# Eight-core macaron block, first expert stage: gates ahead of the split of z on VectorE, and the downs of the unsplit experts between their ups

## The chip, the cores and the metric

The kernel runs on the 8 cores of one Trainium2 chip. Each core works on one sequence of the batch by itself and holds all the weights; the cores exchange nothing. The metric is the device time of the slowest core, in microseconds (us). Times inside a core are counted from that core's own first instruction.

## The reference

One macaron block over x of 8 sequences x 256 tokens x 128 features, in float32:

```python
x = x + 0.5 * ffn(layernorm(x))
x = x + retrieval(layernorm(x))     # causal, decayed scores, no softmax
x = x + 0.5 * ffn(layernorm(x))     # the same weights again

def ffn(x):
    a = softmax((x @ Wq + bq) @ (x @ Wk + bk).T * scale) @ (x @ Wv + bv) @ Wo + bo
    z = x + a
    gates = softmax(z @ Wg + bg)                  # 8 experts, all used
    h = relu(z @ W1[e] + b1[e])                   # 128 -> 512, each expert
    y = sum_e gates[e] * (h @ W2[e] + b2[e])      # 512 -> 128
    return z + y
```

## The kernel before, in words

The core keeps activations transposed: 128 features on the partitions, 256 tokens on the free axis. The program goes through two phases `k` (the two feed-forward halves); between them stands the retrieval. A phase has an attention (`attention`), then an expert stage, then a `fold`.

**The expert stage** works on 16 pairs `p` of 128-wide slices of the hidden dimension, two pairs for each expert (`e = p // 2`). For each pair, TensorE computes an *up* (`up`, lines 370 to 379, into one of four PSUM banks), ScalarE applies bias and ReLU (`relu`, line 544), and TensorE computes a *down* (`down`, lines 381 to 412), which accumulates over the two pairs of an expert. VectorE multiplies the result with the expert's gate and adds it up (`gate`, `add`, lines 716 and 729).

A product in float32 is either *whole* (one float32 matmul, which shows as two records) or *split*: both operands are divided into a high part `hi` in the type float32r and a remainder `lo`, and three float32r products are summed (lines 359, 360, 365 and 407, 408, 411). In the first phase, pairs 0 to 3 and pair 15 are whole (`MODE`, lines 52 and 53), the others split. A split pair needs:

- `zhi` and `zlo`, the split of z: a cast and a subtraction on VectorE (`split_z`, lines 664 to 668);
- `whi` and `wlo`, the split of the weights of its expert: a cast on ScalarE (`cast_w_hi`, line 501) and a subtraction on GpSimd (`split_w_lo`, line 851), twice for each expert, for W1 and W2;
- `hhi` and `hlo`, the split of the ReLU's result: a cast on ScalarE (line 551), for pairs 4, 5 and 6 on VectorE (line 679), and a subtraction on VectorE (line 686).

**The order is written out by hand**, one program for each engine, joined by semaphores. On TensorE the loop of lines 483 to 491 issues the up of pair p and then the down of pair p - 4 (`LAG`); behind up 0 come the logits of the gates (line 417), and behind up 3 (`GATES_T_AT`) the transpose of the gates (line 423), which waits for `gts`:

```python
                for p in range(NPAIR + LAG):
                    if p < NPAIR:
                        up(k, p)
                    if k == 0 and p == 0:
                        logits(k)
                    if p == GATES_T_AT[k]:
                        gates_T(k)
                    if p >= LAG:
                        down(k, p - LAG)
```

VectorE goes through `gate_shift` (lines 691 to 696, which ends in `lsh`), then `split_z` and `residual` (line 672, `facc`), then `gate_sum` (lines 701 and 703) and `gate_norm` (line 707, `gts`); ScalarE makes `lex` of `lsh` in between (line 555). ScalarE's loop of lines 570 to 584 does for each pair the relu, for most the `hhi`, behind pair `GATES_EVAC_AT` the copy of the transposed gates into SBUF (line 559), and the casts of weights that `CASTS_AT` gives for that pair.

SyncE's queue holds the loads of experts 0 to 6 at the start. Then it waits for the copy of the gates, stores them to DRAM (line 261), waits for that, loads them again as two broadcasts to all partitions (line 265), and only then issues the load of expert 7 (line 268) and that of the decay shapes (line 269). ScalarE's casts of expert 7 wait for this load (`w_in[7]`). So does GpSimd, ahead of two casting DMAs of experts 0 and 1 for the second phase (line 842).

Of the kernel before, what the change touches and what calls it, by code (L numbers as in the profile page):

```python
# [20 lines left out]
NPAIR = NE * DQ // PAIR  # L21
# [3 lines left out]
SCALE = float(P) ** -0.5  # L25

LAG = 4
NU = 4
NH = 6
WARM = 15  # L30
# [11 lines left out]
NR = len(RETRIEVED)  # L42


GATES_T_AT = (3, 4)
GATES_EVAC_AT = (2, 2)
GATE_AT = (8, 9, 10, 11, 12, 14)
GATE_HALVES = 2

# [1 line left out]
WHOLE_UP = 4  # L51
# [8 lines left out]

W_HALF = PAIR * P
CASTS_FIRST = ((2, 0), (2, 1))
CASTS_AT = {0: ((3, 0),), 1: ((3, 1),), 2: ((4, 0), (4, 1)), 3: ((5, 0),), 4: ((5, 1),),
            5: ((6, 0),), 6: ((6, 1),), 9: ((7, 0),), 10: ((7, 1),)}
DMA_CASTS = (0, 1)
LOADS_FIRST = 7
DPOW_AT = 11
# [2 lines left out]
def macaron(nc, x, experts, attn_weights, params, identity, decay_shapes, out, gate_rows):  # L70
    ctx = ExitStack()
    with ctx:
# [3 lines left out]
        def bank(name):  # L76
            return ctx.enter_context(nc.psum_tensor(name, [P, 512], F32))
# [70 lines left out]

        up_ps = [bank(f"up_ps{i}") for i in range(NU)]
        down_ps = [bank(f"down_ps{i}") for i in range(4)]  # L150
# [53 lines left out]
        def tile(t):  # L204
            return slice(t * P, (t + 1) * P)

        def pair_bank(k, p):
            return up_ps[(NPAIR * k + p) % NU]

        def slot(k, p):  # L210

            return SPLITS.index((k, p)) % NH

        def kept(k, p):

            return hF[:, KEPT.index((k, p)) % NF, :]

        def hi_of(k, p):

            if (k, p) in HIS_ACT:  # L220
                return hi_act_done, HIS_ACT.index((k, p)) + 1
            return hi_vec_done, HIS_DVE.index((k, p)) + 1

        def lo_of(k, p):

            return lo_done, SPLITS.index((k, p)) + 1
# [17 lines left out]
        def bank_free(k, p):  # L244

            G = NPAIR * k + p - NU
            if G < 0:
# [28 lines left out]
        def _(pe):  # L276
# [72 lines left out]
            def up_high(k, p, i):  # L349

                e, d = p // PPE, (p % PPE) * PAIR + i
                if k == 0 and d == 0:
                    pe.wait_ge(w1hi_done[e], 1)
                if d == 0 and (k == 0 or e in DMA_CASTS):
                    pe.wait_ge(w1lo_done[e], 1)
                if i == 0:
                    pe.wait_ge(*bank_free(k, p))
                dst = pair_bank(k, p)[:, i * SEQ:(i + 1) * SEQ]
                pe.matmul(dst, w1lo[:, e, tile(d)], zhi[:, :], start=True, stop=False)  # L359
                pe.matmul(dst, w1hi[:, e, tile(d)], zhi[:, :], start=False, stop=False)  # L360
# [9 lines left out]
            def up(k, p):  # L370
                if k == 0 and p < WHOLE_UP:
                    up_whole(k, p)
                    return
                if k == 0 and p == WHOLE_UP:
                    pe.wait_ge(zlo_done, 1)
                for i in range(PAIR):
                    if k == 0 or p >= PPE or i > 0:
                        up_high(k, p, i)
                    up_low(k, p, i)

            def down(k, p):
                e = p // PPE
                if p % PPE == 0:

                    if e >= 4:
                        pe.wait_ge(sum_done, (NE - 2) * k + e - 3)
                    if e == 3:

                        pe.wait_ge(gT_done, k + 1)
                dst = down_ps[e % 4][:, 0:SEQ]  # L390
                if MODE[k][p] == WHOLE:
                    pe.wait_ge(relu_done, PAIR * (NPAIR * k + p + 1))
                    for i in range(PAIR):
                        d = (p % PPE) * PAIR + i
                        last = pe.matmul(dst, wraw[:, e, 1, tile(d)], kept(k, p)[:, i * SEQ:(i + 1) * SEQ],  # L395
                                         start=(d == 0), stop=(d == DQ - 1))
                else:
                    if p % PPE == 0:
                        if k == 0:
                            pe.wait_ge(w2hi_done[e], 1)  # L400
                        if k == 0 or e in DMA_CASTS:
                            pe.wait_ge(w2lo_done[e], 1)
                    pe.wait_ge(*hi_of(k, p))
                    for i in range(PAIR):
                        d = (p % PPE) * PAIR + i
                        cols = slice(i * SEQ, (i + 1) * SEQ)
                        pe.matmul(dst, w2lo[:, e, tile(d)], hhi[:, slot(k, p), cols], start=(d == 0), stop=False)  # L407
                        pe.matmul(dst, w2hi[:, e, tile(d)], hhi[:, slot(k, p), cols], start=False, stop=False)  # L408
                        if i == 0:
                            pe.wait_ge(*lo_of(k, p))  # L410
                        last = pe.matmul(dst, w2hi[:, e, tile(d)], hlo[:, slot(k, p), cols], start=False, stop=(d == DQ - 1))  # L411
                last.then_inc(down_ready, 1)

            def logits(k):
                for t in range(TL):
                    pe.wait_ge(z_done, TL * k + t + 1)
                    last = pe.matmul(side[1][:, t * NE:(t + 1) * NE], zF[:, tile(t)], wg, start=True, stop=True)
                last.then_inc(lg_ready, 1)

            def gates_T(k):  # L420
                pe.wait_ge(gts_done, k + 1)
                for t in range(TL):
                    last = pe.transpose(side[1][0:NE, tile(t)], gts[:, t, :], ident)
                last.then_inc(gT_ready, 1)
# [49 lines left out]
            for k in range(PHASES):  # L474
                attention(k)

                if k:
                    pe.wait_ge(zhi_done, 1 + TL)
                    for p in range(PPE):
                        up_high(k, p, 0)  # L480
                    logits(k)
                    pe.wait_ge(zlo_done, k + 1)
                for p in range(NPAIR + LAG):
                    if p < NPAIR:
                        up(k, p)
                    if k == 0 and p == 0:
                        logits(k)
                    if p == GATES_T_AT[k]:
                        gates_T(k)
                    if p >= LAG:  # L490
                        down(k, p - LAG)
                fold(k)
                if k == 0:
                    retrieval()

        @block.scalar
        def _(act):
# [67 lines left out]
            for k in range(PHASES):  # L565
# [4 lines left out]
                for p in range(NPAIR):  # L570
# [3 lines left out]
                    if (k, p) in HIS_ACT:  # L574
                        hi(k, p)
                    if p == GATES_EVAC_AT[k]:
                        gates_T(k)
                    if k == 0:
                        for e, n in CASTS_AT.get(p, ()):
                            cast_w_hi(e, n)  # L580
# [19 lines left out]
        def _(dve):  # L600
# [63 lines left out]
            def split_z():  # L664
                dve.wait_ge(z_done, TL)
                dve.tensor_copy(zhi[:, :], zF[:, :]).then_inc(zhi_done, 1)
                dve.wait_ge(zhi_done, 1)
                dve.tensor_tensor(zlo[:, :], zF[:, :], zhi[:, :].bitcast(F32), ALU.subtract).then_inc(zlo_done, 1)  # L668
# [30 lines left out]
            def gate_sum(k):  # L699
                dve.wait_ge(lex_done, k + 1)  # L700
                dve.tensor_reduce(lsm[:, :], lex[:, :, :], AX_X, ALU.add).then_inc(lsm_done, 1)
                dve.wait_ge(lsm_done, k + 1)
                dve.reciprocal(lrc[:, :], lsm[:, :]).then_inc(lrc_done, 1)

            def gate_norm(k):
                dve.wait_ge(lrc_done, k + 1)
                dve.tensor_tensor(gts[:, :, :], lex[:, :, :], lrc[:, :].unsqueeze(2).to_broadcast([P, TL, NE]),
                                  ALU.mult).then_inc(gts_done, 1)
# [96 lines left out]
            for k in range(PHASES):  # L805
                if k:
                    normalise(2)
                    attention(1)
                gate_shift(k)
                if k == 0:  # L810
                    split_z()
                    residual()
                for p in range(NPAIR):
                    if p == 0:
                        gate_sum(k)
                    if (k, p) in HIS_DVE:
                        hi(k, p)
                    if (k, p) in SPLITS:
                        lo(k, p)
                    for e in range(NE - 2):  # L820
                        if p == GATE_AT[e]:
                            gate(k, e)
                            add(k, e)
                    if p == 0:
                        gate_norm(k)
                gate(k, NE - 2)
                add(k, NE - 2)
                finish(k)
                if k == 0:
                    retrieval()  # L830
# [92 lines left out]
```

## Time and profile before

| what | us |
|---|---|
| runs, median (lowest to highest) | 84.07 (84.06 to 84.38) |
| the profiled execution, its own time | 84.45 |
| its slowest core (5), first to last instruction | 82.7 |
| its other cores | 79.3 to 82.1 |
| core 5: TensorE matmul busy | 75.4 (91%) |
| core 5: VectorE, ScalarE, GpSimd busy | 55.2, 52.7, 25.5 |

In the views, PE is TensorE's matmuls, PEld its weight loads, DVE VectorE, ACT ScalarE, POOL GpSimd and SP SyncE; an engine with a q is its sequencer, which issues DMAs. A row of a timeline gives the start, the time to the end of the last of its instructions, engine, line, operation, output<-inputs, shapes, the count, and in brackets the idle time ahead of it with the one that ended it. `L423` is line 423. "Granted clock" is TensorE's clock as a share of 2.4 GHz.

### The profile page before, as it was taken

The numbers are of one execution on the slowest core, as the hardware profiler recorded it, in microseconds if no ns is written. First come the engines' busy times: TensorE is split into PE (matmuls) and PEld (weight loads), VectorE is DVE, ScalarE is ACT, GpSimd is POOL, SyncE is SP. The second block draws the span as 40 slices with busy tenths as digits, with TensorE's granted clock in tenths as the row PEclk, the third lists the DMA queues.
The fourth block names the chain that finished last, engine by engine and source line by source line (L and its number), as shares of the span: only waits on it lengthen the run. The fifth ranks groups of instructions, "written<-read, shape, count | busy, mean of one in ns | idle before, by whom it ended". The sixth has DMA issues, their size and how long they took to land.

```text
span 82.7 us, 1580 instructions; the slowest of 8 cores (79.3 to 82.7 us)
## 1 busy us (share of the span) xinstructions
PE 75.4 (91%) x549; PEld 71.2 (86%) x549; DVE 55.2 (67%) x148; ACT 52.7 (64%) x131; POOL 25.5 (31%) x30
## 2 busy tenths in 40 slices
PE   4999999906999999999999969999999999999980
PEld 4998979605899999999998949899999999999950
DVE  1446734992088658797979836653858589999960
ACT  2435636964996999999306034714999999998000
POOL 1051003992999619499903120000000000000000
PEclk9999999999579999999999999999999999999999
DMA  1979999820099974910000000000003910000001
GB/s 11 269 180 198 311 319 327 317 81 8 4 61 198 394 298 83 392 48 0 0 0 0 0 0 0 0 8 0 0 4 131 319 65 0 0 0 0 4 0 63
DMA packets 2919, 8.46 MB, mean 102 GB/s; under 512 B 464, under 2 KB 864, under 8 KB 2912
## 3 DMA queue, kind: packets, MB, share of 16 engines
q1 hardware_dynamic: 2336, 7.23, 30.2%
q0 software_dynamic: 288, 1.05, 4.0%
q10 hardware_dynamic: 288, 0.09, 0.4%
q8 instruction: 4, 0.07, 0.3%
q14 instruction: 3, 0.02, 0.1%
HBM read 8.22 MB, written 0.15 MB: 101 GB/s over the span
## 4 chain that ended last, share of the span: by engine, by line
PE 79%; DVE 11%; issue 4%; POOLq 1%; POOL 1%; ACT 1%
PE up_ps L359 9%; PE up_ps L365 8%; PE up_ps L360 8%; PE down_ps L395 8%; PE down_ps L407 8%; PE down_ps L408 7%; PE down_ps L411 7%; PE up_ps L280 7%; PE down_ps L305 2%; DVE facc L672 2%; DVE zlo L668 2%; PE down_ps L318 1%; PE up_ps L346 1%; PE down_ps L326 1%; PE up_ps L326 1%
## 5 line engine op out<-in xcount | busy, mean ns | idle before, releaser
L851 POOL TENSOR_TENSOR wlo<-wraw,whi 128x512 fp32r<-128x512 f32 (+1 forms) x16 | 20.0, 1279 | 9.7 <-ACT whi L501 8.6
L544 ACT ACTIVATE hF<-up_ps,pcol 128x256 f32<-128x256 f32 x42 | 17.1, 469 | 2.8 <-PE up_ps L365 2.8
L359 PE MATMUL up_ps<-zhi,wlo 128*128 128x256 f32 x56 | 17.0, 305 | 0.0
L360 PE MATMUL up_ps<-zhi,whi 128*128 128x256 f32 x56 | 15.9, 285 | 0.0
L365 PE MATMUL up_ps<-zlo,whi 128*128 128x256 f32 x56 | 15.8, 286 | 0.0
L407 PE MATMUL down_ps<-hhi,wlo 128*128 128x256 f32 x52 | 14.7, 283 | 0.0
L408 PE MATMUL down_ps<-hhi,whi 128*128 128x256 f32 x52 | 14.6, 281 | 0.0
L411 PE MATMUL down_ps<-hlo,whi 128*128 128x256 f32 x52 | 14.6, 280 | 0.0
L280 PE MATMUL up_ps<-zeros 128*128 128x256 f32 x59 | 11.3, 336 | 1.2 <-DVE zeros L788 1.2
L686 DVE TENSOR_TENSOR hlo<-hF,hhi 128x512 fp32r<-128x512 f32 x15 | 10.3, 689 | 3.0 <-ACT hhi L551 2.6
L359 PEld LDWEIGHTS up_ps<-zhi,wlo 128*128 128x128 f32 x56 | 10.8, 193 | 0.4
L360 PEld LDWEIGHTS up_ps<-zhi,whi 128*128 128x128 f32 x56 | 10.8, 193 | 0.2
L365 PEld LDWEIGHTS up_ps<-zlo,whi 128*128 128x128 f32 x56 | 10.7, 193 | 0.0
L280 PEld LDWEIGHTS up_ps<-zeros 128*128 128x128 f32 x59 | 9.3, 230 | 1.2 <-DVE zeros L788 1.2
L407 PEld LDWEIGHTS down_ps<-hhi,wlo 128*128 128x128 f32 x52 | 9.8, 188 | 0.0
L408 PEld LDWEIGHTS down_ps<-hhi,whi 128*128 128x128 f32 x52 | 9.8, 188 | 0.0
L411 PEld LDWEIGHTS down_ps<-hlo,whi 128*128 128x128 f32 x52 | 9.8, 188 | 0.0
L686 DVE TENSOR_TENSOR hlo<-up_ps,hhi 128x512 fp32r<-128x512 f32 x11 | 7.6, 688 | 3.1 <-ACT hhi L551 2.2
L544 ACT ACTIVATE up_ps<-up_ps,pcol 128x256 f32<-128x256 f32 x22 | 8.9, 442 | 0.8 <-PE up_ps L365 0.7
L501 ACT CAST whi<-wraw 128x512 fp32r<-128x512 f32 (+1 forms) x12 | 6.9, 594 | 1.5 <-DMA wraw<-experts 1.5
L395 PE MATMUL down_ps<-hF,wraw 128*128 128x256 f32 x24 | 7.2, 432 | 0.0
L551 ACT CAST hhi<-hF 128x512 fp32r<-128x512 f32 x11 | 6.8, 622 | 0.3
(133 smaller groups left out, 117.5 us busy)
## 6 DMA issues: line engine op xcount, KB each, us to landing
wraw<-experts SPq DMA_DIRECT2D x8, 512.0 KB, 10.8
gbc<-gate_rows SPq DMA_DIRECT2D x4, 512.0 KB, 5.5
whi<-experts POOLq DMA_DIRECT2D x2, 512.0 KB, 4.6
shp<-decay_shapes SPq DMA_DIRECT2D x1, 384.0 KB, 8.5
wattn<-attn_weights SPq DMA_DIRECT2D x1, 260.0 KB, 3.0
xs<-x_rows SPq DMA_DIRECT2D x1, 128.0 KB, 2.5
out_rows<-xs SPq DMA_DIRECT2D x1, 128.0 KB, 1.7
ident_t<-identity ACTq DMA_DIRECT2D x1, 64.0 KB, 2.7
```

Source lines behind the costliest of these rows:

```text
L280: pe.matmul(up_ps[2][:, 0:SEQ], zeros[:, 0:P], zeros[:, :], start=True, stop=True)
L359: pe.matmul(dst, w1lo[:, e, tile(d)], zhi[:, :], start=True, stop=False)
L360: pe.matmul(dst, w1hi[:, e, tile(d)], zhi[:, :], start=False, stop=False)
L365: last = pe.matmul(pair_bank(k, p)[:, i * SEQ:(i + 1) * SEQ], w1hi[:, e, tile(d)], zlo[:, :], start=False, stop=True)
L395: last = pe.matmul(dst, wraw[:, e, 1, tile(d)], kept(k, p)[:, i * SEQ:(i + 1) * SEQ], start=(d == 0), stop=(d == DQ - 1))
L407: pe.matmul(dst, w2lo[:, e, tile(d)], hhi[:, slot(k, p), cols], start=(d == 0), stop=False)
L408: pe.matmul(dst, w2hi[:, e, tile(d)], hhi[:, slot(k, p), cols], start=False, stop=False)
L411: last = pe.matmul(dst, w2hi[:, e, tile(d)], hlo[:, slot(k, p), cols], start=False, stop=(d == DQ - 1))
L501: act.copy(whi[:, e, n, cols], wraw[:, e, n, cols]).then_inc((w1hi_done, w2hi_done)[n][e], 1)
L544: act.activation(h, up, ACT.Relu, bias=pcol[:, COL_B1 + n:COL_B1 + n + 1]).then_inc(relu_done, 1)
L686: dve.tensor_tensor(hlo[:, slot(k, p), :], h, hhi[:, slot(k, p), :].bitcast(F32), ALU.subtract).then_inc(lo_done, 1)
L851: pool.tensor_tensor(wlo[:, e, n, cols], wraw[:, e, n, cols], whi[:, e, n, cols].bitcast(F32), ALU.subtract).then_inc((w1lo_done, w2lo_don ...
```

## The change

It touches the first phase. On VectorE, `gate_sum` and `gate_norm` come ahead of `split_z` and `residual`. On TensorE, the downs of pairs 0 to 3 are issued two pairs behind their ups, the transpose of the gates ahead of up 4, and the split pairs' downs three pairs behind their ups instead of four. On ScalarE, the copy of the gates comes behind pair 3 instead of pair 2, and the casts of experts 5 and 7 come one pair earlier in part. The second phase keeps its order; there the change only moves the same calls in the text.

```diff
--- before.py
+++ after.py
@@ -25,6 +25,8 @@
 SCALE = float(P) ** -0.5
 
 LAG = 4
+FIRST_LAG = 3
+WHOLE_LAG = 2
 NU = 4
 NH = 6
 WARM = 15
@@ -42,8 +44,8 @@
 NR = len(RETRIEVED)
 
 
-GATES_T_AT = (3, 4)
-GATES_EVAC_AT = (2, 2)
+GATES_T_AT = 4
+GATES_EVAC_AT = (3, 2)
 GATE_AT = (8, 9, 10, 11, 12, 14)
 GATE_HALVES = 2
 
@@ -60,8 +62,8 @@
 
 W_HALF = PAIR * P
 CASTS_FIRST = ((2, 0), (2, 1))
-CASTS_AT = {0: ((3, 0),), 1: ((3, 1),), 2: ((4, 0), (4, 1)), 3: ((5, 0),), 4: ((5, 1),),
-            5: ((6, 0),), 6: ((6, 1),), 9: ((7, 0),), 10: ((7, 1),)}
+CASTS_AT = {0: ((3, 0),), 1: ((3, 1),), 2: ((4, 0), (4, 1)), 3: ((5, 0), (5, 1)),
+            5: ((6, 0),), 6: ((6, 1),), 8: ((7, 0),), 9: ((7, 1),)}
 DMA_CASTS = (0, 1)
 LOADS_FIRST = 7
 DPOW_AT = 11
@@ -480,15 +482,28 @@
                         up_high(k, p, 0)
                     logits(k)
                     pe.wait_ge(zlo_done, k + 1)
-                for p in range(NPAIR + LAG):
-                    if p < NPAIR:
+                    for p in range(NPAIR + LAG):
+                        if p < NPAIR:
+                            up(k, p)
+                        if p == GATES_T_AT:
+                            gates_T(k)
+                        if p >= LAG:
+                            down(k, p - LAG)
+                else:
+                    up(k, 0)
+                    logits(k)
+                    up(k, 1)
+                    for p in range(WHOLE_LAG, WHOLE_UP + WHOLE_LAG):
+                        if p == GATES_T_AT:
+                            gates_T(k)
                         up(k, p)
-                    if k == 0 and p == 0:
-                        logits(k)
-                    if p == GATES_T_AT[k]:
-                        gates_T(k)
-                    if p >= LAG:
-                        down(k, p - LAG)
+                        down(k, p - WHOLE_LAG)
+                    for p in range(WHOLE_UP + WHOLE_LAG, WHOLE_UP + FIRST_LAG):
+                        up(k, p)
+                    for p in range(WHOLE_UP + FIRST_LAG, NPAIR + FIRST_LAG):
+                        if p < NPAIR:
+                            up(k, p)
+                        down(k, p - FIRST_LAG)
                 fold(k)
                 if k == 0:
                     retrieval()
@@ -808,10 +823,12 @@
                     attention(1)
                 gate_shift(k)
                 if k == 0:
+                    gate_sum(k)
+                    gate_norm(k)
                     split_z()
                     residual()
                 for p in range(NPAIR):
-                    if p == 0:
+                    if k and p == 0:
                         gate_sum(k)
                     if (k, p) in HIS_DVE:
                         hi(k, p)
@@ -821,7 +838,7 @@
                         if p == GATE_AT[e]:
                             gate(k, e)
                             add(k, e)
-                    if p == 0:
+                    if k and p == 0:
                         gate_norm(k)
                 gate(k, NE - 2)
                 add(k, NE - 2)
```

The new order on TensorE in the first phase is: up 0, logits, up 1, up 2, down 0, up 3, down 1, transpose of the gates, up 4, down 2, up 5, down 3, up 6, up 7, down 4, up 8, down 5 and so on to up 15, down 12, and then downs 13, 14 and 15.

## Rows read from the trace of the kernel before

**Rows 1.** The cores of the profiled execution: span and mean granted clock.
```profile
core 0: 80.8 us, clock 1.000
...
core 2: 80.6 us, clock 1.000
...
core 4: 79.6 us, clock 1.000
core 5: 82.7 us, clock 0.979
```

**Rows 2.** The chain that ended last, core 5: start, us, what.
```profile
18.37 0.85 DVE gts L707
```

**Rows 3.** Timeline of TensorE on core 5, from 12 us on.
```profile
13.64 2.84 PE L346 MATMUL up_ps<-zF,wraw 128*128 128x256 f32 x12
19.27 0.38 PE L423 MATMUL down_ps<-ident_t,gts 128*8 128x128 f32 x2 [2.79 <-DVE gts L707]
...
25.03 1.03 PE L395 MATMUL down_ps<-hF,wraw 128*128 128x256 f32 x4
...
40.91 1.03 PE L395 MATMUL down_ps<-hF,wraw 128*128 128x256 f32 x4
```

**Rows 4.** Windows of core 5: length, busy us (instructions) of each engine, clock, DMA share, GB/s.
```profile
20.20:24.20 4.00, 4.00 (x17) 3.50 (x16) 1.13 (x2) 4.00 (x11) 3.55 (x3) 0.57 0.44 23
```

**Rows 5.** Timeline of VectorE on core 5.
```profile
14.23 0.80 DVE L696 TENSOR_TENSOR lsh<-lg,nlmx 128x16 f32<-128x16 f32 x1
14.95 0.28 DVE L666 CAST zhi<-zF 128x256 fp32r<-128x256 f32 x1
15.27 1.38 DVE L668 TENSOR_TENSOR zlo<-zF,zhi 128x256 fp32r<-128x256 f32 x1
16.57 1.49 DVE L672 TENSOR_TENSOR facc<-zF,x2T 128x256 f32<-128x256 f32 x1
```

**Rows 6.** Timeline of GpSimd on core 5.
```profile
13.73 5.46 POOL L851 TENSOR_TENSOR wlo<-wraw,whi 128x512 fp32r<-128x512 f32 x4 [7.13 <-ACT whi L501]
...
30.73 1.28 POOL L842 DMA_DIRECT2D whi<-experts  x2 [2.62 <-DMA wraw<-experts]
```

**Rows 7.** Timeline of ScalarE on core 5.
```profile
19.69 0.36 ACT L559 COPY gT<-down_ps 8x256 f32<-8x256 f32 x1 [1.91 <-PE down_ps L423]
...
31.11 0.62 ACT L501 CAST whi<-wraw 128x512 fp32r<-128x512 f32 x1
...
37.77 0.82 ACT L544 ACTIVATE up_ps<-up_ps,pcol 128x256 f32<-128x256 f32 x2
38.62 0.59 ACT L551 CAST hhi<-up_ps 128x512 fp32r<-128x512 f32 x1
39.10 0.85 ACT L544 ACTIVATE hF<-up_ps,pcol 128x256 f32<-128x256 f32 x2
```

**Rows 8.** Timeline of SyncE's queue on core 5.
```profile
22.36 0.43 SPq L268 DMA_DIRECT2D wraw<-experts  x1
```

**Rows 9.** Timeline of VectorE on core 5, the split of pair 14.
```profile
39.31 0.69 DVE L686 TENSOR_TENSOR hlo<-up_ps,hhi 128x512 fp32r<-128x512 f32 x1 [0.52 <-ACT hhi L551]
```

**Rows 10.** Timelines of core 4: TensorE, ScalarE and GpSimd.
```profile
17.55 0.38 PE L423 MATMUL down_ps<-ident_t,gts 128*8 128x128 f32 x2 [1.10 <-DVE gts L707]
...
17.96 0.36 ACT L559 COPY gT<-down_ps 8x256 f32<-8x256 f32 x1
...
26.64 1.28 POOL L842 DMA_DIRECT2D whi<-experts  x2 [0.21 <-issue]
```

**Rows 11.** Timelines of core 2: ScalarE and GpSimd.
```profile
18.47 0.36 ACT L559 COPY gT<-down_ps 8x256 f32<-8x256 f32 x1
...
29.49 1.28 POOL L842 DMA_DIRECT2D whi<-experts  x2 [2.54 <-DMA wraw<-experts]
```

**Rows 12.** Timelines of core 3: ScalarE and GpSimd.
```profile
18.41 0.36 ACT L559 COPY gT<-down_ps 8x256 f32<-8x256 f32 x1
...
28.74 1.28 POOL L842 DMA_DIRECT2D whi<-experts  x2 [1.88 <-DMA wraw<-experts]
```

## The prediction

> **What bounds the kernel now.** The metric is the slowest of eight cores, so I read the view of the cores first [rows 1]: core 5 decides with 82.7 us, the others end up to 3.1 us earlier. The profiled execution took 84.45 us, about 1.8 more than that span; the median of the runs is 84.07, 0.38 lower. Each core's times count from its own first instruction. I work with differences of the slowest span and put them on the median. The measurement can tell 0.5% (0.42 us) from nothing.
>
> Next the chain of waits of core 5. TensorE leads nearly all of it, with one hole in the first expert stage: VectorE's gates (`gts`) [rows 2]. On TensorE [rows 3] the three whole ups start at 13.64 and take 2.84; then it is idle for 2.79 until the transpose of the gates at 19.27. Behind the idle time the granted clock falls: 0.57 over 20.2 to 24.2 [rows 4], between the levels 1.2 and 2.4 GHz, which costs 4 x 0.43 = 1.7 us.
>
> Why is `gts` late? VectorE's instructions with two SBUF inputs stretch [rows 5]: `lsh` with 16 columns takes 0.80, `zlo` 1.38. GpSimd runs four weight splits back to back, 5.46 for four, 1.37 each, so with ends near 15.1, 16.5, 17.8 and 19.2 [rows 6]. `lsh`, `zlo`, `facc` and `gts` end at 15.03, 16.65, 18.06 and 19.22: each waited for GpSimd's current instruction.
>
> **The change part by part, core 5.**
> *Gates first.* The sum and reciprocal of the gates, 0.2 us each, come right behind `lex`; `gts` then takes the boundary near 16.4 instead of 19.2. `zlo` gets the next, 17.9, and `facc` 19.3, over 8 us ahead of its first reader. So the gates gain 2.8 us and the split of z loses 1.3.
> *Downs among the ups.* A whole pair costs TensorE about 0.86 (1.03 busy with the tail of the last [rows 3]). Ups 1 to 3 (2.56 without the tail) and downs 0 and 1 (1.71) end at 13.64 + 4.27 = 17.9. The relus that the downs need are done: ScalarE idles 1.91 ahead of 19.69 [rows 7], so relu 2 ended at 17.78, and relu 1 a cast and a relu pair earlier, near 16.4, before down 1 at 17.05. Gates and `zlo` are ready, so up 4 starts at 18.1. Before, transpose at 19.27 with both downs still to come: gain 1.37 + 1.71, plus 1.7 of clock, 4.8 us. Lag 3 instead of 4 issues one down earlier in each place and adds no matmul.
> *The copy of the gates on ScalarE.* It moves behind relu 3, so two casts of expert 4 and one relu pair come first. By busy times 0.62 + 0.62 + 0.82 = 2.06 [rows 7], less 0.1 of overlap each, about 1.73. Before, ScalarE had idled 1.91 there; the copy goes from 19.69 to 19.4 or 19.8: unmoved.
> *The casts of expert 7* go from behind pair 9 to behind pair 8. They wait for the last load of weights, which SyncE issues only behind the copy of the gates, its store and two broadcasts, at 22.36 [rows 8]. GpSimd waits for the same landing, until 30.73 [rows 6]; ScalarE came to its cast at 31.11 [rows 7], just after it. This is where the gain goes. From the copy, ScalarE now has four casts, five relu pairs and two `hhi` casts to do: 0.36 + 4 x 0.62 + 5 x 0.82 + 2 x 0.59 = 8.1 by busy times, less overlap 7.2. It stands at the cast from 26.6 to 27.5. The load has become earlier by 0.3 at most, with the copy: 30.4. It waits 3 to 4 us, and behind it in its queue are relu 9 and everything after; TensorE stops at down 9, VectorE at its `hlo`.
>
> *The sum from that landing.* Call the time when the cast can start L. Before, from cast to `hhi` of pair 14 took 38.62 - 31.11 = 7.51. Pair 9 now comes behind the cast too: one pair is 39.10 - 37.77 = 1.33 [rows 7]. `hlo` of pair 14 starts 0.69 after `hhi` and takes 0.69 [rows 9]; the rest of down 14 takes about 0.5; from the start of down 15, 40.91, to the end of the span is 41.8 [rows 1, 3]. So span = L + 7.51 + 1.33 + 0.69 + 0.69 + 0.5 + 41.8 = **L + 52.5**. Before, without the 1.33 and from 31.11, this gives down 15 at 40.5 against 40.91: ScalarE was 0.4 off the path. Core 5: 30.4 + 52.5 = 82.9, +0.2. The 4.8 us on TensorE are hidden by a wait.
>
> *The other cores* lose. On core 4 [rows 10] TensorE was idle only 1.10 ahead of the transpose, without a fall of the clock, and ScalarE did not wait ahead of its copy at 17.96; there the copy moves by the full 1.73, and with it store, broadcasts and load. The load was usable at 26.64 or sooner. Core 4: at least 26.64 + 1.73 + 52.5 = 80.9, against 79.56. Core 2 [rows 11]: copy at 18.47, landing seen at 29.49; moved by 1.73, L = 31.2, span 83.7 against 80.6. Core 3 [rows 12]: 28.74 + 1.73 = 30.5, span 83.0.
>
> *The unknown is the time from copy to landing* once all cores ask at other times. Before it was 11.0 on cores 2 and 5, 10.3 on core 3, at most 8.7 on core 4. Core 2 issued together with core 3 and had 11.0; core 4 issued some 1.8 ahead of core 5 and had 8.7. In the new kernel the copies stand at 19.4 (core 5), 19.7 (4), 20.1 (3) and 20.2 (2), all close together, so the early start of core 4 is gone. With both bounds on core 2: 20.2 + 8.7 = 28.9 gives 81.4, 20.2 + 11.0 gives 83.7. I take 10.5, nearest to cores 2, 3 and 5, which asked beside others: L = 30.7, slowest span 83.2, +0.5. On the median: 84.07 + 0.5 = **84.6 us**.
>
> The Trainium skill (HBM Reference, Specifications) says that two cores of a pair share the bandwidth of their HBM domain. If cores 4 and 5 are one, core 4's shorter wait and core 5's longer one agree with it. By the rule alone they would meet at some 9.8 and end near 82.0, while 2 and 3, which already shared, would stay at 83.7 and 83.0; the sum would be 85.1.
>
> **Rivals.**
> *The landing becomes quicker (faster).* For: on core 5 the load took 8.4 us from issue (22.36 to 30.73), and part of it ran against earlier requests of others; if the demands spread, 9.0 from copy is possible. Against: the pair of cores that asked together had 10.3 and 11.0. Price: L = 29.2 on core 2, span 81.7, so -1.0 and 83.1 us. It decides from a delay under 9.6 on every core. If the landing were ahead of ScalarE everywhere, TensorE would bound: core 5 at 82.7 - 4.8 = 77.9 or a little more, and core 0, which has no fall of the clock and gains little, 80.6 of its 80.8 [rows 1]: 82.0 us.
> *An exact trade (no change).* Delays of 9.6 to 10.4 on the last core: spans of 82.3 to 83.1, 83.7 to 84.5 us. The 4.8 us of core 5 go into the wait, the others rise to where it was.
> *The clock falls behind the new wait (slower still).* TensorE would stop at down 9 for about 1.5 to 2.5 us; it fell after 2.79 idle, not after 1.10. If it falls, matmuls at half rate for some 4 us cost up to 1.7, of which the 1.3 per pair that ScalarE sets anyway cover half: 85.5 us.
> *`zhi` is blocked.* Before, the copy of z took 0.28 right behind `lsh` [rows 5], so I let it follow `gts` as freely. If it has to wait for a split, `zlo` comes 1.4 later, near 19.3, and up 4 at 19.4. Where the load decides, this lies ahead of a wait of 3 us and costs nothing; only where it does not, 1.2 us: 83.2 instead of 82.0. The Trainium skill (SBUF — State Buffer, Who interferes with whom) has a rule for this: a VectorE copy in a two-port mode is shut out for the whole of a GpSimd instruction that came first. By the rule up 4 starts at 19.4, by the row at 18.1.
>
> **How the numbers follow.** The forecast has 0.37 and the clock's rival 0.08, together slower by over 0.5%: 0.45. The exact trade: 0.30. Quicker landing: 0.25, of which 0.04 for full hiding, half of it with a late `zhi`. The range leaves out full hiding and the worst of the clock's case: low 83.2 (delay near 9.1), high 85.5 (delay 11.0 and a core that starts late, or a partial fall of the clock).
>
> **What would show it.** Right, if after the change: `gts` ends near 16.4 on core 5 and TensorE has no idle time over 0.5 at the transpose; the clock stays full at 20 to 24; ScalarE has an idle time of 2 to 4 us ahead of the cast of expert 7 with the load as its releaser, and TensorE one at down 9 near 30; the gates' copy on core 2 is near 20.2; cores that were quick have grown by 1.5 to 3 us. Wrong, if ScalarE does not wait there or under 1 us (the load landed before 28); then the faster case holds. If the fast cores have not grown, the step on the moved copy fails.

## The result: slower, and more so than forecast

| | before | changed |
|---|---|---|
| runs, median (lowest to highest), us | 84.06 (83.96 to 84.38) | 85.81 (85.50 to 86.24) |
| ratio to before, 95% interval | | 1.020 (1.014 to 1.027) |
| the profiled execution, its own time | 84.45 | 85.50 |
| its cores, shortest to longest span | 79.3 to 82.7 | 80.4 to 83.7 |

A second measurement on another chip gave 1.020 (1.011 to 1.029), experiment 5. So the change costs 2.0%; 84.6 was forecast, with 83.2 to 85.5. The ratios here and below leave out executions over 1.5% above the fastest of their kernel, or with one half of the chip slower at a lower clock, while the medians in the text are over all of them.

The view of the cores of the changed kernel, which answers to [rows 1]:

```profile
core 0: 80.5 us, clock 1.000
core 1: 82.7 us, clock 0.996
core 2: 83.4 us, clock 0.997
core 3: 81.3 us, clock 0.997
core 4: 83.7 us, clock 1.000
core 5: 80.4 us, clock 1.000
core 6: 82.0 us, clock 0.998
core 7: 81.2 us, clock 0.996
```

In this execution no core stands at 0.979 any more; in each of the other three runs one to three cores do (0.979 or 0.98). The chain that ended last, core 4 (start, length, what), from 19 us on, cut:

```profile
19.11 1.03 ACT whi L516 x2
...
20.88 0.22 ACT gT L574
21.11 1.30 DMA gate_rows<-gT
...
23.29 7.64 DMA wraw<-experts
30.96 0.62 ACT whi L516
...
39.78 0.59 ACT hhi L566
40.47 0.70 DVE hlo L701
```

Before, this stretch was TensorE's nearly throughout. Now the chain goes from ScalarE's casts of expert 4 over the copy of the gates, their store and the load of expert 7 (7.64 us behind its issue) to the cast of expert 7, and stays with ScalarE to the end of the stage. The timeline of ScalarE on core 4 shows the wait, to be held against [rows 7]:

```profile
20.74 0.34 ACT L574 COPY gT<-down_ps 8x256 f32<-8x256 f32 x1
...
30.96 0.62 ACT L516 CAST whi<-wraw 128x512 fp32r<-128x512 f32 x1 [2.97 <-DMA wraw<-experts]
```

The bracket is the idle time and its releaser: 2.97 us, the load. It is the same on core 2, which starts its work earlier:

```profile
30.66 0.62 ACT L516 CAST whi<-wraw 128x512 fp32r<-128x512 f32 x1 [3.51 <-DMA wraw<-experts]
```

TensorE pays for it, in its timeline on core 4:

```profile
13.99 1.13 PE L348 MATMUL up_ps<-zF,wraw 128*128 128x128 f32 x8
...
19.73 0.38 PE L425 MATMUL down_ps<-ident_t,gts 128*8 128x128 f32 x2
...
32.96 0.38 PE L409 MATMUL down_ps<-hhi,wlo 128*128 128x256 f32 x1 [1.24 <-ACT hhi L566]
33.69 0.39 PE L413 MATMUL down_ps<-hlo,whi 128*128 128x256 f32 x1 [0.22 <-DVE hlo L701]
```

The idle time ahead of the transpose [rows 3] is gone, and one ahead of down 9 has come. The first row is the one that the prediction overlooked: core 4 starts its first up at 13.99, the other seven cores at 11.94 to 12.57. A core that starts its first up near 14 is called a late core below.

On VectorE the gates came first as meant. Its timeline on core 4:

```profile
17.05 0.17 DVE L722 TENSOR_TENSOR gts<-lex,lrc 128x16 f32<-128x16 f32 x1
17.14 0.28 DVE L681 CAST zhi<-zF 128x256 fp32r<-128x256 f32 x1
17.46 1.38 DVE L683 TENSOR_TENSOR zlo<-zF,zhi 128x256 fp32r<-128x256 f32 x1
```

`gts` ends at 17.22, but TensorE transposes it at 19.73: ups and downs stand between. In this kernel that delay costs nothing yet: the copy has no bracket on any core, so ScalarE came to it only after the transpose was there.

### The profile page after: what moved, and what is told of

It is laid out like the page before. It is cut to its first block, busy times and chain, and to the rows that moved or that the text cites. A ratio compares the mean times of both kernels' runs of the same rounds, so it can differ in the third digit from the quotient of the medians.

```text
span 83.7 us, 1580 instructions; the slowest of 8 cores (80.4 to 83.7 us)
## 1 busy us (share of the span) xinstructions
PE 76.2 (91%) x549; PEld 71.1 (85%) x549; DVE 54.9 (66%) x148; ACT 52.4 (63%) x131; POOL 25.4 (30%) x30
## 3 DMA queue, kind: packets, MB, share of 16 engines
q0 software_dynamic: 288, 1.05, 4.0%
## 4 chain that ended last, share of the span: by engine, by line
PE 48%; DMA 16%; ACT 15%; DVE 8%; issue 6%; SPq 1%; POOLq 1%; POOL 1%; DVEq 0%; ACTq 0%
DMA wraw<-experts 9%; PE down_ps L413 5%; DMA wattn<-attn_weights 5%; PE up_ps L361 5%; ACT up_ps L559 5%; PE up_ps L367 5%; PE down_ps L410 5%; PE down_ps L409 5%; PE up_ps L362 5%; ACT whi L516 3%; ACT hF L559 3%; PE down_ps L397 2%; PE up_ps L282 2%; DVE ex L664 2%; DVE hlo L701 2%
## 5 line engine op out<-in xcount | busy, mean ns | idle before, releaser
L361 PE MATMUL up_ps<-zhi,wlo 128*128 128x256 f32 x56 | 16.2, 290 | 0.0
L413 PE MATMUL down_ps<-hlo,whi 128*128 128x256 f32 x52 | 15.1, 290 | 1.2 <-DVE hlo L701 1.1
L701 DVE TENSOR_TENSOR hlo<-hF,hhi 128x512 fp32r<-128x512 f32 x15 | 10.2, 689 | 3.0 <-ACT hhi L566 2.5
L362 PEld LDWEIGHTS up_ps<-zhi,whi 128*128 128x128 f32 x56 | 10.5, 188 | 0.1
L367 PEld LDWEIGHTS up_ps<-zlo,whi 128*128 128x128 f32 x56 | 10.5, 188 | 0.0
L731 DVE SCALAR_TENSOR_TENSOR down_ps<-down_ps,pcol,gbc 128x256 f32<-128x256 f32 x14 | 6.8, 483 | 0.0
## 6 DMA issues: line engine op xcount, KB each, us to landing
wraw<-experts SPq DMA_DIRECT2D x8, 512.0 KB, 10.2
```

The costliest lines, as they stand in the source:

```text
L367: last = pe.matmul(pair_bank(k, p)[:, i * SEQ:(i + 1) * SEQ], w1hi[:, e, tile(d)], zlo[:, :], start=False, stop=True)
L701: dve.tensor_tensor(hlo[:, slot(k, p), :], h, hhi[:, slot(k, p), :].bitcast(F32), ALU.subtract).then_inc(lo_done, 1)
```

## The experiments

All ratios are to the kernel before, run on the same chip at the same time, with 95% intervals. A point is 1% of the time of the kernel before.

**1. The casts of expert 7 back behind pairs 9 and 10.**
```diff
-            5: ((6, 0),), 6: ((6, 1),), 8: ((7, 0),), 9: ((7, 1),)}
+            5: ((6, 0),), 6: ((6, 1),), 9: ((7, 0),), 10: ((7, 1),)}
```


> The change with one part undone: ScalarE's casts of expert 7 behind pairs 9 and 10 again, all else as changed. Theory (the wait for the load of expert 7 sets the end of the stage): ScalarE does relu and hhi of pair 9 (1.33 us by the trace of before) ahead of the wait, so the chain from the landing is 1.33 shorter on every core: 84.5 us (84.2 to 84.8), about 1.3 below the changed kernel; ScalarE still idles ahead of the cast, 1.3 us less than in the changed kernel (3.0 on its slowest core). Rival (the new order on TensorE or the later zlo costs the time, the wait only fills slack): the change's 85.8 stays within 0.3. Second rival (the landing is so late that only its time counts and the work ahead of it does not): also 85.8.


Measured: 84.43 us, ratio 1.000 (0.994 to 1.005), so 2.0 points below the change; both rivals fall. On its core 2, ScalarE starts the cast at 30.45 after 1.93 of idle time and the span is 81.9: span = L + 51.4, against L + 52.7 on core 2 of the changed kernel (30.66 and 83.4). The difference is the one pair, 1.3 us. Both cores start at 12.4.

**2. The copy of the gates back behind pair 2.**
```diff
-GATES_EVAC_AT = (3, 2)
+GATES_EVAC_AT = (2, 2)
```


> The change with another part undone: ScalarE copies the transposed gates behind pair 2 again, ahead of the casts of expert 4 and of relu 3. Theory: the copy starts at 18.1 to 18.5 instead of 18.6 to 20.7, the store, the broadcasts and the load of expert 7 follow it, and on the slowest cores the landing comes 1.0 to 1.7 us sooner: 84.5 us (84.1 to 85.0). Rival (landings are set by what all cores ask of the memory together, not by when a core asks): the delay from copy to landing grows by what the copy gains and the time stays at 85.6 to 85.9. If the TensorE order costs the time: 85.8 too, with landings sooner.


Measured: 84.77 us, ratio 1.003 (0.999 to 1.008): 1.7 points below the change, but the ratio rests on seven of its ten runs. The other three took 85.38, 85.80 and 86.17, and the one of 85.80 is the one with a trace. In it the copy waits 0.3 to 1.3 us for the transpose on every core. Its late cores 1 and 3 copy at 20.31 and 20.25, at most 0.8 sooner than the late cores of the changed kernel, wait 1.67 and 2.07 for the load and end at 83.7 and 84.0, like those of the changed kernel (83.6 to 84.4, see experiment 5). So the gain stands in the seven runs alone, and that it comes from a landing 1.0 to 1.7 us sooner on the slowest core, as the theory had it, is not shown.

**3. The load of expert 7 at the start.**
```diff
-            for e in range(LOADS_FIRST):
+            for e in range(NE):
                 sp.dma_start(wraw[:, e, :, :], experts[:, e, :, :]).then_inc(w_in[e], 16)
...
-                    for e in range(LOADS_FIRST, NE):
-                        sp.dma_start(wraw[:, e, :, :], experts[:, e, :, :]).then_inc(w_in[e], 16)
```


> The changed kernel with the load of expert 7 issued at the start behind those of experts 0 to 6, instead of behind the copy of the gates, its store and the broadcasts. Theory: ScalarE never idles ahead of the cast of expert 7, TensorE has no idle time at down 9, and the stage is bound by TensorE: down 15 three or more us sooner, slowest core 80.5 to 81.2, 82.5 us (82.0 to 83.0), below before (84.06). Rival (the wait is not what costs): 85 or more. Third way (the eighth load slows the seven others, which are on the path at the start of the stage): ScalarE's first cast of weights starts later and some of the gain goes, 83 to 84.


Measured: 82.06 us, ratio 0.975 (0.968 to 0.982). One transfer issued elsewhere takes 4.5 points off the changed kernel and makes it faster than before. Even a core that starts late no longer waits; ScalarE's timeline on core 4 (first up at 13.90) has no bracket at the cast of expert 7:

```profile
27.80 0.62 ACT L514 CAST whi<-wraw 128x512 fp32r<-128x512 f32 x1
```

I had expected that TensorE would bound now; it does not. On core 3, 72% of the chain from 18 to 40 us is ScalarE's, half of that in the relus of `up_ps` (the line is cut by the view):

```profile
by line: ACT up_ps L557 36.9%; ACT whi L514 18.6%; issue 11.8%; ACT hhi L564 8.6%; ACT hF L557 5.0%; PE down_ps L395 3.9%; DVE hlo L699 3.2%; PE down_ps L430 3.1%; ACT dpow L597 2.8%; PE down_ps L411 2.3%; DVE stats L773 1.4%; PE down_ps L4
```

**4. The gates alone moved, in the kernel before.**
```diff
                 if k == 0:
+                    gate_sum(k)
+                    gate_norm(k)
                     split_z()
                     residual()
                 for p in range(NPAIR):
-                    if p == 0:
+                    if k and p == 0:
                         gate_sum(k)
...
-                    if p == 0:
+                    if k and p == 0:
                         gate_norm(k)
```


> The kernel before with one part of the change alone: sum, reciprocal and product of the gates ahead of the split of z on VectorE. TensorE's order, the place of the copy and the casts stay. Theory: gts ends near 16.4 also on the cores where GpSimd never pauses; up 4 there waits for zlo, 17.9, instead of the transpose at 19.3; two short idle times take the place of a long one, so the clock stays full; together 1.3 + 1.7 us on those cores, and their load of expert 7 is asked for about 1.5 us sooner. Cores that were quick gain nothing. The slowest is then one of those or a core that starts late, near 81: 82.6 us (82.2 to 83.2). Rival (the split of z takes over as the wait and the clock falls as before): 83.8 to 84.1, no change.


Measured: 83.19 us, ratio 0.987 (0.977 to 0.997), just inside the forecast. This part is good by itself. TensorE's timeline on core 0:

```profile
16.71 0.38 PE L423 MATMUL down_ps<-ident_t,gts 128*8 128x128 f32 x2
18.32 0.39 PE L359 MATMUL up_ps<-zhi,wlo 128*128 128x256 f32 x1 [1.23 <-DVE zlo L668]
```

TensorE now waits 1.23 for `zlo`, and no core's mean clock is under 0.996 in this execution; one core of another run has 0.979. The transpose comes at 16.71, 1.4 sooner than on core 2 of the changed kernel (18.13), which starts about as early.

**5. The change again**, with the next three.


> The changed kernel once more, for a comparison on the chip of the three below. Theory: 85.8 us again (85.5 to 86.2), slowest core 83.5 to 84.5 by L + 52.5 with L at 31 to 32. If the 85.8 was a matter of that chip or hour: 84.5 to 85.3.


Measured: 86.07 us, ratio 1.020 (1.011 to 1.029). Its cores:

```profile
core 0: 84.2 us, clock 1.000
core 1: 80.8 us, clock 1.000
...
core 3: 84.0 us, clock 1.000
core 4: 83.6 us, clock 1.000
core 5: 84.4 us, clock 0.980
core 6: 83.2 us, clock 1.000
```

Cores 0, 3, 4 and 5 issue their first up at 14.0 to 14.25; core 1 at 12.65, and it ends about 3 us sooner. All eight cores have spans of L + 52.7 to 52.8: core 5 has its cast at 31.64 and ends at 84.4, core 1 at 28.08 and 80.8:

```profile
31.64 0.62 ACT L516 CAST whi<-wraw 128x512 fp32r<-128x512 f32 x1 [3.40 <-DMA wraw<-experts]
```

Core 5 also has a low clock, and here it stands behind the new wait: TensorE idles 1.67 ahead of down 9 at 33.64, and in the view of windows (as [rows 4]) the clock over the next stretch is 0.57:

```profile
34.00:38.00 4.00, 3.78 (x20) 3.64 (x19) 3.35 (x8) 3.90 (x10) 2.28 (x3) 0.57 0.88 260
```

It costs nothing. Core 0 idles 1.71 at the same place, keeps the full clock and takes as long from L to the end: 84.2 - 31.43 is 52.8, as is 84.4 - 31.64. ScalarE sets the pace there.

**6. Gates first and load 7 at the start, TensorE and ScalarE in the order of before** (the edits of 3 and 4).


> The kernel before with the gates ahead of the split of z and with the load of expert 7 at the start; TensorE's order, the copy and the casts as before. It differs from the changed kernel with the early load (82.06) by TensorE's order with ScalarE's places alone. Theory: the downs among the ups fill the 0.5 to 1.2 us that TensorE idles for zlo when only the gates move, and that is all that they are worth: 82.9 us (82.6 to 83.2), 0.5 to 1.1 above 82.06. Rival (the order on TensorE is worth nothing, since ScalarE's queue bounds the stage behind it): 82.1. Second rival (the order costs time by itself): under 81.8.


Measured: 82.97 us over four runs; the ratio, 0.972 (0.963 to 0.981), rests on two of them (81.53 and 82.06). By it the rival held: without a wait for the load, the downs among the ups are worth nothing that can be measured (0.972 against 0.975). The traced execution agrees: TensorE idles 0.9 to 1.8 for `zlo` on seven cores, and yet the slowest ends at 80.3, against 80.6 in experiment 3. But in the other two runs (83.88 and 84.07) the slowest cores have a clock of 0.979 and end at 82.1 and 82.3. Nothing of the kind came in the four runs of experiment 3, and no trace shows where that clock fell, so whether TensorE's order guards against it stays open.

**7. Both undone** (the edits of 1 and 2).


> The changed kernel with both undone, the casts of expert 7 behind pairs 9 and 10 and the copy of the gates behind pair 2; gates first and TensorE's new order are kept. Alone the two gave 1.4 and 1.0 us. Theory: both act on the same wait, one shortens what follows it, the other brings it forward, so they add as long as ScalarE still waits: 83.5 us (83.1 to 84.0). Rival (they overlap: with one undone little of the wait is left for the other): 84.2 or more. If it comes below 83.2, TensorE's order is worth more than nothing even with the load behind the gates.


Measured: 84.37 us, ratio 1.001 (0.997 to 1.006). The theory fell: the two do not add, the rival held. With them undone the only differences from experiment 4 are TensorE's order and the place of a cast of expert 5, and that is 1.5 points worse. ScalarE's timeline on core 4, a late core (14.10), says why:

```profile
20.25 0.36 ACT L574 COPY gT<-down_ps 8x256 f32<-8x256 f32 x1 [1.05 <-PE down_ps L425]
...
30.98 0.62 ACT L516 CAST whi<-wraw 128x512 fp32r<-128x512 f32 x1 [0.42 <-DMA wraw<-experts]
```

The copy has its early place, but ScalarE waits 1.05 ahead of it for the transpose (L425), which TensorE issues behind downs 0 and 1. The late core of experiment 4, core 2 (14.16), has both 1.1 sooner:

```profile
19.17 0.35 ACT L559 COPY gT<-down_ps 8x256 f32<-8x256 f32 x1
...
29.88 0.62 ACT L501 CAST whi<-wraw 128x512 fp32r<-128x512 f32 x1 [0.42 <-DMA wraw<-experts]
```

It ends at 81.3, against 82.5.

**8. The casts of expert 7 behind pairs 10 and 11**, else the change.
```diff
-            5: ((6, 0),), 6: ((6, 1),), 8: ((7, 0),), 9: ((7, 1),)}
+            5: ((6, 0),), 6: ((6, 1),), 10: ((7, 0),), 11: ((7, 1),)}
```


> The changed kernel with the casts of expert 7 one pair later again than in the kernel before, behind pairs 10 and 11, the load and the copy where the change has them. Theory: another 1.33 us of ScalarE's work comes ahead of the wait, so L + 49.9 gives 81.3 for L = 31.4, where TensorE bounds about as much: 83.3 us (82.9 to 83.8), 1.1 below the kernel with the casts behind pair 9. Rival (up 14, which needs the split of expert 7's weights, becomes late instead): TensorE idles at up 14, 84.2 or more.


Measured: 83.46 us, ratio 0.990 (0.986 to 0.994), as the theory said. The landing is as late as ever; more of ScalarE's work stands ahead of the wait. On its core 3, a late one, the cast starts at 31.49 after only 0.68 of idle time, and the span is 81.6, L + 50.1 where L + 49.9 was forecast.

**9. Experiment 7 with the transpose ahead of up 3 and down 1.**
```diff
                     for p in range(WHOLE_LAG, WHOLE_UP + WHOLE_LAG):
-                        if p == GATES_T_AT:
+                        if p == GATES_T_AT - 1:
                             gates_T(k)
```


> The kernel with both undone (84.37), and with the transpose of the gates issued ahead of up 3 and down 1 on TensorE instead of behind them. Theory: TensorE's new order costs what it delays the transpose: with the gates alone moved it was issued at 16.3 to 16.7, with the downs among the ups at 18.1, and the copy, the store and the load of expert 7 follow it. Now the transpose comes at 16.4, the copy behind relu 2 at 17.2 to 17.7 instead of 18.3, the load 0.6 to 1.0 sooner: 83.7 us (83.4 to 84.0). Rival (the landing does not follow the copy): 84.4.


Measured: 82.86 us, ratio 0.978 (0.972 to 0.984): 2.3 points from the place of two small transposes, more than expected (83.7). On core 3, which starts late (14.19), TensorE and ScalarE:

```profile
18.20 0.38 PE L425 MATMUL down_ps<-ident_t,gts 128*8 128x128 f32 x2
```
```profile
19.16 0.34 ACT L574 COPY gT<-down_ps 8x256 f32<-8x256 f32 x1
...
29.50 0.62 ACT L516 CAST whi<-wraw 128x512 fp32r<-128x512 f32 x1
```

Against core 4 of experiment 7 the transpose is 1.6 sooner, the copy 1.1, the cast 1.5, and there is no wait on this core.

**10. Load 7 at the start alone**, in the kernel before (the edit of 3).


> The kernel before with nothing changed but the load of expert 7 at the start. Theory: the slowest cores of before were bound by the late gates and the fall of the clock behind TensorE's idle time, and their ScalarE hardly waited for the load (0 to 0.6 us); they stay near 82.3 us, so 83.9 us (83.6 to 84.3), no change, and some cores still show a clock of 0.98. Rival (the load was the bound of before too, and is the whole gain of the kernels with the early load, 82.0): 82.0 to 83.0. If the eighth load harms the first seven: over 84.5.


Measured: 84.32 us, ratio 0.995 (0.992 to 0.999). Nearly nothing, as expected: on core 0 of its profile (clock 0.979, 82.0 us) TensorE still waits for the gates, by the view of waits (us in all, times, longest):

```profile
PE down_ps L421 <- DVE gts L705: 2.2, 1, 2.2
```

**11. Experiment 3 with the `hhi` of pair 13 on VectorE.**
```diff
-HI_ON_DVE = ((4, 5, 6), (1, 4, 7, 10))
+HI_ON_DVE = ((4, 5, 6, 13), (1, 4, 7, 10))
```


> The changed kernel with the load of expert 7 at the start (82.06), and the cast to hhi of pair 13 on VectorE instead of ScalarE. Theory: with no wait for the load, ScalarE's own work bounds the stage; its queue is without idle time from 18 to 36 us on core 3 of that run, and TensorE and VectorE wait for it. One cast less gives 0.4 to 0.5 us: 81.6 us (81.3 to 81.9). Rival (VectorE, which has the hlo casts and the gates there, takes the wait over): 82.0 to 82.3.


Measured: 83.02 us, ratio 0.981 (0.973 to 0.988). No gain over 0.975; the theory, which asked for 0.97, fell. In the chain of its core 7, VectorE's gate stands ahead of the cast, and `hlo` behind it, as the rival had it:

```profile
35.64 0.49 DVE down_ps L729
...
36.50 0.69 DVE hhi L692
...
37.28 0.70 DVE hlo L699
```

**12. Experiment 9 with load 7 at the start.**


> The kernel with the transpose earlier and both undone (82.86, ratio 0.978), and the load of expert 7 at the start. Theory: with the load behind the gates, the places of transpose, copy and casts were worth 3 us together; with the load at the start nothing waits for them, and they are worth nothing beyond what the early load alone gave to the changed kernel: ratio 0.972 to 0.977 to the kernel before, 82.0 us if that is 84.3, within 0.3 of the changed kernel with the early load (0.9748). Rival (the places matter by themselves, so the gains add): ratio under 0.965, 81.3 us or less.


Measured: 82.10 us, ratio 0.976 (0.969 to 0.983). The gains do not add, as the theory of the wait says. Experiments 3, 6, 9 and 12 stand at 0.972 to 0.978 with intervals that overlap; which of them is best can't be told.

## Why the prediction was wrong

**Most of the mechanism came as forecast.** `gts` stood ahead of the split; TensorE had no idle time at the transpose; the clock was full at 20 to 24 on all eight cores; ScalarE idled 1.4 to 3.5 us ahead of the cast of expert 7, with the load as releaser; TensorE idled at down 9; the copy on core 2 was at 19.95 (20.2 forecast), and that core ended at 83.4 (83.2 forecast). That the wait is the cost is shown: take it away and 4.5 points go (experiment 3); move ScalarE's work alone ahead of it and 2.0 and 3.0 go (1 and 8).

**The step that failed is "The other cores", and with it the choice of the slowest.** The sum was made for cores 2 to 5, with 20.2 for the latest copy. Core 0 of the kernel before started its first up at 14.12, 1.4 to 1.8 us behind those, and ended at 80.8 [rows 1], 1.9 below the slowest; I left it to the upper end of the range ("a core that starts late"). But an end that is set by the landing goes with the time of the copy, and the copy of a late core is late: 20.74 on core 4 of the changed kernel, 20.75 to 21.02 on the four late cores of experiment 5. Those four had delays of 10.1 to 10.7 from copy to landing, so 20.9 + 10.4 + 52.7 = 84.0, and ended at 83.6 to 84.4; the four slowest spans of the changed kernel's first four runs were 83.7, 83.9, 84.1 and 84.4. The cores of experiment 5 that started at 12.5 to 12.7 ended at 80.3 to 81.7. In the trace of the kernel before the late core was not the slowest; the change made it so.

Two things limit this. In the first trace of the changed kernel the late core ended only 0.3 behind core 2, which started on time; whether the slowest cores of its other three runs started late, no trace shows. And a copy can be late without a late start: on core 2 ScalarE idled 1.20 ahead of `lex`, waiting for `lsh`, and on core 5 not at all. Their copies stood at 19.95 and 18.68, though their first ups started only 0.2 apart.

**Two smaller terms.** The end of the span was put at L + 52.5 and measured L + 52.7 (core 4: 83.7 - 30.96; core 2: 83.4 - 30.66). And I put the difference of two profiled spans on a median that was 0.38 below its profiled execution: 83.2 + 1.8 would have been 85.0, not 84.6. The changed kernel's profiled execution was the quickest of its four, so the offset did not carry over. Together: 84.6, plus 0.4 for the offset, 0.2 for what follows L, 0.7 for the later copy and less 0.1 for the delay, is 85.8. The last two are taken from the late cores of experiment 5.

**Core 5, on which the parts were reckoned, came out otherwise.** `lsh` took 0.17 there, `gts` ended at 15.47 instead of 16.4, the copy stood at 18.68 instead of 19.4, the delay was 8.9, and the span 80.4, where 82.9 was forecast. Nor were the 4.8 us on TensorE only hidden by the wait. With the wait gone the slowest core ended at 80.6 (experiment 3), not near 77.9: ScalarE bounds there. Beside the early load alone (0.995, experiment 10) the rest of the change gave 2.0 points, 1.7 us. A small slip beside these: the quickest core before was core 6, 3.4 us below core 5, not 3.1.

**The delay from copy to landing**, the unknown that I had priced at 10.5, was 10.2 on core 4 and 10.7 on core 2, well placed for the slowest, but 8.9 to 9.2 on cores 0, 3, 5 and 6. The rule of the Trainium skill (HBM Reference, Specifications), that two cores of a pair share the bandwidth, gave 85.1, nearer to the result. But it did not get there as it said: cores 4 and 5 were to meet at 9.8 and had 10.2 and 8.9, and cores 2 and 3 were to stay near 11.0 and 10.3 and had 10.7 and 9.1. As each core's times count from its own start, how far two cores' transfers overlap can't be read, and the runs neither bear the rule out nor speak against it. Between copy and landing the queue also carries two broadcasts of 512 KB, as much each as the load; from 23 to 27 us core 2 moved 90 to 164 GB/s, and core 5 from 22 to 27 us 258 to 401. What slows the transfers of core 2 stays open, and so does why a core starts late.

**What I didn't see at all** is that TensorE's new order holds the transpose back. I set its 17.9 against the 19.27 of core 5 and called it a gain. With the gates alone moved it stood at 16.1 to 16.7 on the cores that start on time (experiment 4). In the changed kernel this is hidden by the late place of the copy; once the copy is early, ScalarE waits for the transpose (experiments 2 and 7), and experiments 7 and 9 show its place to be worth 2.3 points then.

**Rivals.** The clock did fall behind the new wait, on core 5 of experiment 5 after 1.67 us of idle time, but the rival's price for it, up to 1.7 us with half of it covered, was nothing there. It did not fall in the first trace of the changed kernel, after up to 1.70, and where it fell in the other runs no trace shows. The quicker landing, a delay under 9.6, came on four of eight cores, and it had to come on every one. The exact trade (83.7 to 84.5 us) did not come. `zhi` was not blocked in the changed kernel's two traces.

## What to carry to other kernels

When a stall is taken off one engine, ask what each moved step issues for others, and follow it to the transfers: here a copy of 0.35 us and the transposes ahead of it started the load that the end of the stage waited for. A wait in an in-order queue costs by what stands behind it, so a wait for a late transfer goes as far back as its readers allow, or the transfer comes first. And where the metric is the slowest core, do the sum also for the core that starts latest, not only for the one that was slowest before: the change may move the bound to something that the others' spread runs into.

## What the runs showed of the hardware

While GpSimd runs its weight splits, VectorE's instructions with two SBUF inputs end about when GpSimd's current one does, at most some 0.2 us later ([rows 5] and [rows 6], GpSimd's ends worked out from 5.46 for four): `gts` of 16 columns took 0.85 in the kernel before [rows 2] and 0.17 on core 4 of the changed one, where it started while GpSimd paused (16.34 to 17.20). The rival that a plain copy is shut out too did not come in the two profiles of the changed kernel (0.28 or 0.29 on all their cores), but on two cores of experiment 1. VectorE's timeline on core 6 there:

```profile
15.33 0.55 DVE L722 TENSOR_TENSOR gts<-lex,lrc 128x16 f32<-128x16 f32 x1
15.80 1.42 DVE L681 CAST zhi<-zF 128x256 fp32r<-128x256 f32 x1
17.26 1.38 DVE L683 TENSOR_TENSOR zlo<-zF,zhi 128x256 fp32r<-128x256 f32 x1
```

The cast takes 1.42 instead of 0.28, and `zlo` another instruction of GpSimd. By the rule of the Trainium skill (SBUF — State Buffer, Who interferes with whom), that whoever issues first holds the shared ports for the whole instruction, both outcomes are possible, and the rows show both.

TensorE's clock fell to 0.57 over 4 us after 2.79 us of idle time in the kernel before [rows 4], and to the same after 1.67 in experiment 5; it stayed full after 2.56 on core 1 of the kernel before and after 2.60 on core 1 of experiment 10. The idle time just ahead does not tell by itself whether it falls.
